# Cross-attention: another order of the projections and output steps within a loop body, layer norm applied two steps later

**Profile.** The page is one execution under the profiler, slowest core; times in us unless marked ns, Lnnn a source line. Parts: engine busy times, 40 slices in busy tenths (PEclk is TensorE's granted clock), DMA queues, the critical chain, the costliest instruction groups (busy, mean ns, idle before and its releaser), DMA issues. The chain is left out here.

```text
span 749.4 us, 18591 instructions
## 1 busy us (share of the span) xinstructions
PE 618.8 (83%) x6652; PEld 526.8 (70%) x6672; DVE 485.6 (65%) x998; ACT 387.4 (52%) x1013; POOL 180.9 (24%) x170
## 2 busy tenths in 40 slices
PE   3387698889898989985987898988989898488586
PEld 2376586778787878763876787787969696344585
DVE  3156366777767776775688757657575747368885
ACT  3167376777777777773431323232323223268883
POOL 4440415151515151500010202212121202040121
PEclk9789799999999999996999999999999999789897
DMA  6569345555645564420200000000000000000011
GB/s 224 126 155 312 88 118 134 135 140 130 146 117 143 126 149 116 115 56 31 83 3 1 2 1 0 0 0 0 0 0 0 0 0 2 8 1 1 1 56 57
DMA packets 33795, 52.00 MB, mean 69 GB/s; under 512 B 5313, under 2 KB 13633, under 8 KB 33761
## 3 DMA queue, kind: packets, MB, share of 16 engines
q1 hardware_dynamic: 29216, 42.75, 22.4%
q10 hardware_dynamic: 4352, 8.39, 4.0%
q0 software_dynamic: 192, 0.39, 0.2%
HBM read 17.96 MB, written 2.10 MB: 27 GB/s over the span
## 5 line engine op out<-in xcount | busy, mean ns | idle before, releaser
L547 ACT ACTIVATE Pr<-pS,nmax 128x256 f32<-128x256 f32 x256 | 119.2, 476 | 61.8 <-DVE nmax L643 60.8
L643 DVE TENSOR_REDUCE nmax<-pS 128x2 f32<-128x512 f32 x128 | 87.8, 687 | 76.3 <-PE pS L404 75.7
L325 POOL TENSOR_TENSOR Qst<-Qraw,rows_of 96x1024 fp32r<-96x1024 f32 x32 | 59.9, 1891 | 92.8 <-DMA Qraw<-QSh 89.9
L414 PE MATMUL pT<-ident,Pr 128*128 128x128 f32 x512 | 77.6, 274 | 0.2 <-ACT Pr L547 0.2
L404 PE MATMUL pS<-Kst,Qst 96*128 96x256 f32 x256 | 60.1, 317 | 15.8 <-POOL Qst L325 10.1
L1017 ACT ACTIVATE a_Pr<-a_Pr 128x512 f32<-128x512 f32 x32 | 20.1, 629 | 80.4 <-DVE a_Pr L1128 80.4
L414 PEld LDWEIGHTS pT<-ident,Pr 128*128 128x128 f32 x512 | 59.6, 141 | 0.4 <-ACT Pr L547 0.4
L404 PEld LDWEIGHTS pS<-Kst,Qst 96*128 96x128 f32 x256 | 40.3, 194 | 25.6 <-issue 15.2
L117 POOL TENSOR_SCALAR a_vare<-a_mv 128x2 f32<-128x2 f32 x15 | 3.3, 217 | 217.9 <-DVE a_mv L110 217.9
L554 ACT ACTIVATE PT<-pT 128x512 f32<-128x512 f32 x64 | 38.2, 598 | 30.2 <-PE pT L414 28.5
L547 ACT ACTIVATION_READ_ACCUMULATOR Pr<-pS,nmax 128x1 f32 x256 | 52.5, 205 | 0.0
(11 more groups left out here) (249 smaller groups left out, 1945.4 us busy)
## 6 DMA issues: line engine op xcount, KB each, us to landing
Kst<-KSh SPq DMA_DIRECT2D x128, 128.0 KB, 2.5
CT<-ctxT ACTq DMA_DIRECT2D x16, 512.0 KB, 5.0
Kst<-KSl SPq DMA_DIRECT2D x64, 128.0 KB, 2.5
Qraw<-QSh SPq DMA_DIRECT2D x60, 64.0 KB, 2.0
X<-x SPq DMA_DIRECT2D x4, 512.0 KB, 9.2
out<-X SPq DMA_DIRECT2D x4, 512.0 KB, 2.9
Qraw<-QSl SPq DMA_DIRECT2D x30, 64.0 KB, 2.0
raw<-awq SPq DMA_DIRECT2D x1, 1024.0 KB, 6.0
```

The costliest lines, as they stand in the source:

```text
L325: last = pool.tensor_tensor(Qst[r][:, :, :, :, h2, :].rearrange("p j g a q -> p (j g a) q"), Qraw[:, :, r].rearrange("p j g a q -> p j (g ...
L414: last = pe.transpose(pT[s % 2][:, t, k, :], Pr[s % 2][:, t, P * k:P * k + P], ident[:, :])
L547: act.activation(Pr[c % 2][:, t, :], pS[c % 2][:, t, :], ACT.Exp, bias=nmax[c % 2][:, t:t + 1], accum_out=rsum[par][:, c // 4, 2 * (c % 4) ...
L643: dve.tensor_reduce(nmax[s % 2][:, :], pS[s % 2][:, :, :], AX.X, ALU.max, negate=True).then_inc(maxed, 1)
```

**Timings so far.**

| | before |
|---|---|
| median of 3 runs | 747.81 us (747.48 to 753.23) |
| the profiled execution | 751.17 us, span 749.4 us, granted clock 0.932 |
| PE busy | 618.8 us (83%) |
| VectorE, ScalarE, GpSimd busy | 485.6, 387.4, 180.9 us |
| copy of transposed probabilities, ScalarE L554 | 598 ns, 64 times |
| restack DMA of K, issue to landing | 2.5 us median |
| PE busy, 129 to 167 us (about one body) | 34.66 of 38.00 us, at granted clock 1.00 |

**Reference program.**

```python
# x: (32, 64, 256), ctx: (32, 256, 256), 16 heads of 16
def xattn(queries, keys, values, Wq, Wk, Wv, Wo):
    q = split_heads(queries @ Wq)
    k = split_heads(keys @ Wk)
    v = split_heads(values @ Wv)
    attn = softmax(einsum('bhqd,bhkd->bhqk', q, k), axis=-1)
    out = einsum('bhqk,bhkd->bhqd', attn, v)
    return merge_heads(out) @ Wo
x = x + xattn(layernorm(x), ctx, ctx, Wq, Wk, Wv, Wo)
x = x + self_attention(layernorm(x))
x = x + feed_forward(layernorm(x))
```

**Patch.** The order of the ten projection events over the sixteen steps is another: the two V parts of the next tile come in steps 0 and 1, X in 3 and no longer 1, Q in 5 and no longer 3, K in 6 and 7, V in 9 and 10. `normalize` is called in step 2. The three output steps on TensorE move from 10, 12, 14 (and 2, 4, 6) to 11, 12, 15 (and 2, 4, 8), and `add_rows` from 15 and 7 to 0 of the next body and 9. The high parts of the context are made in steps 2 and 11 and no longer 3 and 10. Counts in waits follow. Everything that is computed stays the same.

```diff
-        EVENTS = {0: (0, "V", 1, 0), 1: (1, "X", 2, 0), 2: (2, "V", 1, 1), 3: (3, "Q", 2, 0), 5: (4, "K", 2, 0),
-                  6: (5, "K", 2, 1), 8: (6, "V", 2, 0), 9: (7, "V", 2, 1), 13: (8, "K", 3, 0), 14: (9, "K", 3, 1)}
+        EVENTS = {0: (0, "V", 1, 0), 1: (1, "V", 1, 1), 3: (2, "X", 2, 0), 5: (3, "Q", 2, 0), 6: (4, "K", 2, 0),
+                  7: (5, "K", 2, 1), 9: (6, "V", 2, 0), 10: (7, "V", 2, 1), 13: (8, "K", 3, 0), 14: (9, "K", 3, 1)}
@@ tensor engine
-                    pe.wait_ge(lo, EV0 + EV * i + (2 if last else 3) if par else 6 if first else EV0 + EV * i - 2)
+                    pe.wait_ge(lo, EV0 + EV * i + 2 if par else 6 if first else EV0 + EV * i - 2)
...
-                        project(r, k, kind, part, 2 * i + ahead, r - 1)
+                        project(r, k, kind, part, 2 * i + ahead, r)
                     if s % 2 == 0 and not (first and s == 0):
                         weigh(i, s - 2, last)
-                    if s == 10 or (s == 2 and not first):
+                    if s == 11 or (s == 2 and not first):
                         turn_o(2 * i + (s - 10) // 8)
                     if s == 12 or (s == 4 and not first):
                         turn_back(2 * i + (s - 12) // 8)
-                    if s == 14 or (s == 6 and not first):
-                        project_out(2 * i + (s - 14) // 8)
+                    if s == 15 or (s == 8 and not first):
+                        project_out(2 * i + (s - 15) // 7)
@@ scalar engine
-                    if s == 3 and not last:
-                        ctx_high(0, i + 2, EV0 + EV * i + 3)
-                    if s == 10 and not last:
+                    if s == 2 and not last:
+                        ctx_high(0, i + 2, EV0 + EV * i + 2)
+                    if s == 11 and not last:
                         ctx_high(1, i + 2, EV0 + EV * i + 8)
@@ vector engine
-                    if s == 0 and not last:
+                    if s == 2 and not last:
                         normalize(i + 1)
...
-                    if s == 15 or (s == 7 and not first):
-                        add_rows(2 * i + (s - 15) // 8)
+                    if (s == 0 or s == 9) and not first:
+                        add_rows(2 * i - (2 if s == 0 else 1))
 
             steps(dve, body)
             invert(PAIRS - 1, 1)
+            add_rows(PAIRS - 2)
```

**Estimate beforehand.** The prediction took the chain Q starts (restack DMAs, GpSimd, K's DMAs), 22.0 us to step 14, to bound the loop. Outside it -2.2 + 1.6 + 0.7 + 0.5 gave about +0.6 us a quad, 3 us over six: 750 us, range 741 to 757.

**Effect.** Slower: a run takes 0.76% more time than it did.

The changed kernel takes 756.12 us (median of 20 runs, 752.51 to 762.03); the kernel before took 750.07 us (median of 20, 746.72 to 754.67). The ratio is 1.0076, 95% interval 1.0058 to 1.0094: slower by three quarters of a per cent. The profiled execution took 753.39 us, span 751.6 us, granted clock 0.939; that of before took 751.17 us, so the two profiled executions lie closer together (2.2 us) than the medians (6.05 us).

What follows compares the result with a forecast made beforehand.

Steps and rivals of the forecast that it cites:

- The chain holds the loop: Cross-attention loop, Q's start to step 14: a chain through DMAs and GpSimd sets 22.0 us, which TensorE's savings can't shorten.
- The two waits of 2.2 us a body vanish: TensorE's waits before the normalized rows' transposes (1.30 us) and the next V projection (0.90 us) go: 2.2 us a quad.
- What now stands before Q, put at 1.6 us: Q moves from step 3 to 5: two more steps of scores, transposes and weighing precede it, about 1.6 us.
- New waits, put at 0.7 us before Q and 0.5 us in step 2: Q closely following X adds 0.7 us of waiting; VectorE, crowded with low parts and inversion, perhaps 0.5 us at step 2.
- The sum: Per quad, -2.2 + 1.6 + 0.7 + 0.5, about +0.6 us; times six, 3 us slower at most likely.
- The forecast time, 750 us: Whole kernel: 750 us, range 741 to 757; within 1% of the kernel before 0.70, slower by over 1% 0.14.
- The way to a faster kernel, that the chain has slack and half of the removed waits is kept: Loop: more chain slack than read, 1.5 us kept in each of seven quads, near 737 us; faster by over 1% 0.16.
- The other way, that Q comes as early as before: Loop, Q's start: the alternative route to the same 1.5 us kept in each of seven quads, near 737 us.

**Why the forecast held, and where a step of it was off.**

The cause of the measured loss of 6.05 us (750.07 to 756.12) is that in each steady body of the cross-attention loop the projection of Q starts 1.17 us later, counted from the scores of step 14, while the chain that hangs on it still takes 22.0 us. Q's low part, twelve restack DMAs of Q and twelve of K through one queue, and beside them GpSimd's mask of Q and its low part of the context, end in the K projection of step 13 and the scores of step 14. A body is 37.84 us long and was 36.58. With the chain left whole and the projection of Q started sooner again (14.49 us after those scores), the changed order took 742.49 us.

| kernel | step 14 to Q, us | Q to step 14, us | body, us | median, us |
|---|---|---|---|---|
| before | 14.64 | 21.94 | 36.58 | 750.07 |
| changed | 15.81 | 22.03 | 37.84 | 756.12 |
| changed, X and Q one step sooner | 14.49 | 21.88 | 36.37 | 742.49 |
| before, Q one step later | 15.30 | 21.91 | 37.21 | 749.98 |
| changed, GpSimd's mask of Q and context part swapped | 17.17 (clock down) | 22.01 | 39.18 | 762.55 |
| changed, output steps put back | 16.04 | 22.04 | 38.08 | 759.49 |
| changed, six of Q's twelve DMAs left out | 15.80 | 19.03 | 34.83 | 732.28 |
| before, six of Q's twelve DMAs left out | 15.93 (clock down) | 21.85 | 37.78 | 749.27 |

(Bodies at full granted clock but for those marked. The two kernels with six DMAs leave out part of the computation.) In six kernels with different work between Q and step 14 that stretch is 21.9 to 22.0 us, and only the run with half of Q's DMAs in the changed order moves it, to 19.03 us.

- **The chain holds the loop.** It was said that TensorE's savings between Q and step 14 can't shorten 22.0 us, and that new waits would appear at steps 13 and 14. So it was: K of step 13 waited 2.4 us in a usual body (14.9 us in six) and the scores of step 14 about 0.6. The new order cut TensorE's own time in that stretch from 21.85 to 19.03 us, as the two runs with half of Q's DMAs show; with the chain whole, all of it turned into waiting.
- **The two waits of 2.2 us a body vanish.** They did: 13.3 us of TensorE's waits for the normalized rows and the V copy in six bodies were gone from the profile.
- **What now stands before Q, put at 1.6 us.** This is the term of the sum that was mis-sized. Two steps of scores and transposes were added ahead of Q. The one that also weighs and turns an output back takes 1.64 us by itself (210.97 to 212.61), the other 0.67 us, as in the kernel before (211.46 to 212.13): 2.3 us.
- **New waits, put at 0.7 us before Q and 0.5 us in step 2.** They are 0.28 and 0.78 us: each off, and that their sum (1.06) is near the 1.2 is luck. The 0.7 doesn't follow from what it was worked out from either: 0.60, 0.61 and 0.69 us less some 1.5 us are 0.4. The wait in step 2 was put down to a crowded VectorE; the profile names ScalarE's copy of the transposed probabilities as what ended it.
- **The sum.** With the measured terms, -2.19 + 2.31 + 1.06 = +1.18 us, against a measured +1.17 us in that stretch, where +0.6 was forecast. The whole body grew by 1.26 us. Five steady bodies of that make 6.3 us at full clock; the forecast counted six (six times 0.6 is 3.6 us, put as 3) and left out the start of the loop, where the new order is 3.0 us ahead in the profiles by the second body (119.97 and 122.94 us). How the medians' 6.05 us, twice the forecast 3 us, divide between the bodies, the start and the clock isn't shown: the profiled executions differ by 2.2 us only, and the one of the changed kernel had a granted clock of 0.939, where the median of its twenty executions is 0.933.
- **The forecast time, 750 us.** It was counted from 747.81 us, the median of three executions of the kernel before; the median of twenty is 750.07 us. So of the 6.1 us between forecast and result 2.3 are the base's, and the result lies within the range, 0.9 us under its upper end.
- **The way to a faster kernel, that the chain has slack and half of the removed waits is kept.** The slack isn't there: TensorE's own pace in the old order, 21.85 us with half of Q's DMAs, is the length of the chain within 0.1 us, and that kernel took 749.27 us against 750.71 us of the kernel before beside it, inside the uncertainty. The other way, that Q comes as early as before, is real: the changed order with X and Q one step sooner, nothing left out, took 742.49 us, and with the chain shorter by six DMAs 732.28 us.

What the forecast left out is the clock: the same waits for XN and V that it meant to remove are followed by a lowered clock in some bodies of the kernel before, at 1.3 us or more each. It may also be why moving Q alone one step later in the kernel before, with 0.63 us more in a body at full clock, was not measurably slower (749.98 us): the median granted clock of its executions is 0.939, that of the kernel before beside it 0.933. That the clock is what hid it is argued from these figures and wasn't isolated.

The row with the largest wait of the changed kernel named GpSimd's context part (14.9 us). Giving that part precedence over the mask of Q took this wait away and put 18.8 us for K's DMAs in its place. The chain has two branches; behind the wait of 2.37 us for the one, the other held TensorE for only 0.56 us more, though in the swapped order it held it for 2.98.

**What to carry to other kernels.**

When work in a loop is reordered, find the longest chain through the other engines and the DMA queue that starts in a body and ends in it, and measure two stretches: from its start to its end, and from its end to the next start. Work moved from the first stretch into the second costs its full time if the chain is the longer path, however many small waits the move takes away; here 2.2 us of waits went, and 2.3 us of work moved ahead of Q and 1.1 us of new waits came.

A queue that issues 24 transfers one after another at some 0.64 us each (218.32 to 233.85 us in the changed kernel) is most of such a chain, though the DMA engines are little more than half busy (share 0.53 from 91 to 322 us). The Trainium skill, "DMA: Bandwidth & Descriptors", under "Rules for kernel authors", says that spreading DMAs over SP, ACT and GpSimd brings no bandwidth and "only saves sequencer issue time"; the issues on the queue, 0.56 to 0.65 us each in the trace, take 15.5 of this chain's 22.0 us, but no run here spread them.

**What the runs showed of the hardware.**

The granted clock falls after waits much shorter than I had thought, in some bodies and not in others of the same kernel. Windows of the kernel before (us, then PE, PEld, DVE, ACT, POOL busy, PEclk, DMA share, GB/s), with the waits of 1.29 and 0.90 us between 204 and 208:

```profile
201.00:204.00 3.00, 3.00 (x37) 2.60 (x35) 2.93 (x8) 1.46 (x5) 0.29 (x2) 1.00 0.64 195
204.00:207.00 3.00, 1.51 (x12) 1.10 (x10) 2.27 (x9) 2.63 (x11) 0.63 (x1) 1.00 0.93 180
207.00:210.00 3.00, 2.31 (x11) 2.31 (x12) 2.44 (x5) 2.05 (x7) 0.00 (x0) 0.58 0.99 275
210.00:213.00 3.00, 3.00 (x34) 2.56 (x34) 1.03 (x3) 1.63 (x3) 0.93 (x1) 0.85 0.78 174
```

After two waits of 2.19 us in sum the clock is near the lower of its two levels, 1.2 GHz, for some 3 us. A body with this drop took 37.94 us (Q's first DMA at 178.67 and 216.61) and one without it 36.63 (142.04 to 178.67): 1.3 us, as much as the whole effect of the change on a body. The kernel before had it in three of six bodies after 91 us of the profiled execution; the old order with half of Q's DMAs, with the same two waits, in five in a row, and the old order with Q alone one step later, again with the same waits, in none of its last five. The changed kernel, with waits of 2.4 to 3.0 us, had it in two bodies of six. So the waits alone don't decide it, and what does isn't shown. With GpSimd's calls swapped a wait of about 3.0 us and the drop came in every body:

```profile
195.00:198.00 3.00, 0.21 (x1) 0.22 (x2) 0.00 (x0) 0.00 (x0) 3.00 (x2) 0.88 0.63 143
198.00:201.00 3.00, 3.00 (x11) 2.67 (x12) 1.01 (x2) 1.53 (x5) 2.44 (x2) 0.55 0.00 0
201.00:204.00 3.00, 3.00 (x36) 2.44 (x35) 1.85 (x4) 1.82 (x7) 0.00 (x0) 1.00 0.20 36
```

The 17.17 us from step 14 to Q in this body, against 15.81 in the changed kernel at full clock, are 1.36 us more for the same work; it is the shortest of that kernel's six (up to 18.67). That the same kernel shows the drop in one body and not in the next resembles a remark of the Trainium skill, "TensorE: Matmul & The Clock Gate", under "What's actually happening", made of the slow matmuls at a kernel's start and not of a loop: that their number is "run-variable". In this case the kernel before has the drop in three bodies of six. So a difference of under a per cent between two orders can't be worked out from waits alone: what the clock does after them counts as much.
